# Recurrent layers of a four-layer block: the scale-and-add inputs of the first mixing and of the feed-forward moved from VectorE to ScalarE and GpSimd, with a new priority table

**Profiler page.** How to read it: one execution, slowest core, us unless ns; L and a number is a source line. 1 busy time by engine, 2 the same in 40 slices (tenths; PEclk the granted TensorE clock), 3 DMA queues, 4 the chain that set the end, 5 groups by cost and what they waited for, 6 DMA issues and landing times.

```text
span 3131.2 us, 37100 instructions
## 1 busy us (share of the span) xinstructions
PE 2914.7 (93%) x14360; PEld 2231.4 (71%) x14360; DVE 1751.2 (56%) x3448; ACT 1209.0 (39%) x2736; POOL 752.4 (24%) x364
## 2 busy tenths in 40 slices
PE   8988998998997899999999999999999899999899
PEld 4533444443443698888888888888888788888788
DVE  1138868488894355455565465565465565464442
ACT  1122323222233244445444344444454354353432
POOL 0026646365553111211211111211111111111010
PEclk9988899998998899999999999999999999999999
DMA  4311011020112000101110111110111110110110
GB/s 191 153 53 41 27 52 41 27 73 8 41 54 107 14 28 28 54 28 50 58 41 28 41 41 48 60 41 28 41 41 47 61 41 28 41 41 28 41 43 35
DMA packets 33086, 152.41 MB, mean 49 GB/s; under 512 B 5696, under 2 KB 14912, under 8 KB 18448
## 3 DMA queue, kind: packets, MB, share of 16 engines
q1 hardware_dynamic: 32912, 150.04, 13.8%
HBM read 148.06 MB, written 1.84 MB: 48 GB/s over the span
## 4 chain that ended last, share of the span: by engine, by line
PE 75%; DVE 14%; ACT 7%; issue 3%; DMA 1%; POOL 1%; SPq 0%; ACTq 0%; DVEq 0%; POOLq 0%
PE ps L1040 18%; PE ps L1134 13%; PE ps L1247 5%; PE ps L1249 5%; PE ps L1248 5%; PE ps L1267 3%; PE ps L1265 3%; PE ps L1266 3%; PE ps L1302 3%; DVE scratch L1918 3%; ACT w_hi L1344 2%; PE ps L1174 2%; PE ps L1289 2%; PE ps L1214 2%; DVE pt L951 2%
## 5 line engine op out<-in xcount | busy, mean ns | idle before, releaser
L951 POOL TENSOR_TENSOR w_lo<-raw,w_hi 128x2048 fp32r<-128x2048 f32 (+1 forms) x72 | 313.4, 4352 | 1744.5 <-ACT w_hi L1344 1744.5
L1265 PE MATMUL ps<-ctx_hi,w_hi 128*128 128x376 f32 x1024 | 348.9, 341 | 3.2 <-DVE q_lo L1685 3.2
L1266 PE MATMUL ps<-ctx_lo,w_hi 128*128 128x376 f32 x1024 | 344.2, 336 | 0.0
L1267 PE MATMUL ps<-ctx_hi,w_lo 128*128 128x376 f32 x1024 | 343.6, 336 | 0.0
L1247 PE MATMUL ps<-w_hi,ctx_hi 128*128 128x512 f32 (+1 forms) x768 | 308.0, 401 | 9.1 <-DVE ctx_lo L951 5.5
L1985 POOL TENSOR_TENSOR buf<-buf,r 128x896 f32<-128x896 f32 x128 | 270.3, 2113 | 179.8 <-DVE buf L1833 152.6
L1625 ACT ACTIVATE scratch<-ps,soft 112x376 f32<-112x376 f32 x256 | 147.0, 574 | 407.1 <-DVE soft L1914 406.6
L1248 PE MATMUL ps<-w_lo,ctx_hi 128*128 128x512 f32 (+1 forms) x768 | 304.0, 396 | 0.0
L1249 PE MATMUL ps<-w_hi,ctx_lo 128*128 128x512 f32 (+1 forms) x768 | 303.3, 395 | 0.0
L1833 DVE TENSOR_TENSOR_SCAN buf<-w,ps 128x448 f32<-128x448 f32 x256 | 269.0, 1073 | 9.3 <-PE ps L1214 4.0
L1302 PE MATMUL ps<-pt,v_hi 128*128 128x224 f32 (+1 forms) x768 | 219.0, 320 | 58.7 <-DVE pt L951 58.7
(11 more groups left out here) (277 smaller groups left out, 6132.2 us busy)
## 6 DMA issues: line engine op xcount, KB each, us to landing
raw<-weights SPq DMA_DIRECT2D x72, 1024.0 KB, 4.8
plain<-weights SPq DMA_DIRECT2D x40, 1024.0 KB, 4.8
ctx_raw<-ctxT SPq DMA_DIRECT2D x48, 188.0 KB, 2.4
r<-ctxT SPq DMA_DIRECT2D x3, 752.0 KB, 7.0
k<-ctxT SPq DMA_DIRECT2D x3, 752.0 KB, 9.8
w<-ctxT SPq DMA_DIRECT2D x3, 752.0 KB, 12.5
v<-ctxT SPq DMA_DIRECT2D x3, 752.0 KB, 15.2
x<-xT SPq DMA_DIRECT2D x2, 896.0 KB, 13.8
```

The costliest lines, as they stand in the source:

```text
L951: return e.tensor_tensor(dst, src, hi.bitcast(F32), ALU.subtract)
L1265: e.matmul(ps[:, bank, 0:SP], hi, ctx_pair[0][:, bb, ct, :], start=ct == 0, stop=False)
L1266: e.matmul(ps[:, bank, 0:SP], hi, ctx_pair[1][:, bb, ct, :], start=False, stop=False)
L1267: m = e.matmul(ps[:, bank, 0:SP], lo, ctx_pair[0][:, bb, ct, :], start=False, stop=ct == CT - 1)
```

**Starting point.**

| | us |
|---|---|
| time, median of 3 runs | 3129.46 |
| the profiled execution's own time | 3133.02 |
| its span in the profile | 3131.2 |
| TensorE busy | 2914.7 (93%) |
| VectorE busy | 1751.2 (56%) |
| ScalarE busy | 1209.0 (39%) |
| GpSimd busy | 752.4 (24%) |

**Reference program.**

```python
xa = _ln(x, ln1_w, ln1_b)
sx = concat([state[:, i0 + 1][:, None], xa[:, :-1]], axis=1) - xa
xxx = xa + sx * maa_x                         # first mixing input
t = tanh(xxx @ maa_w1).reshape(B, L, 5, -1)
m = einsum('blfd,fdc->blfc', t, maa_w2)       # five mixes: w, k, v, r, g
xw = xa + sx * (maa_w + mw)                   # and so for k, v, r, g
w = exp(-exp(time_decay + tanh(xw @ decay_w1) @ decay_w2))
r, k, v = xr @ Wr.T, xk @ Wk.T, xv @ Wv.T
g = silu(xg @ Wg.T)
# scan over time, per head: out = r (u * k v^T + s);  s = k v^T + w * s
y = group_norm(outs) * gn_w + gn_b
x = x + y * g @ Wo.T
xc = _ln(x, ln2_w, ln2_b)
sxc = concat([state[:, i0][:, None], xc[:, :-1]], axis=1) - xc
xk2 = xc + sxc * fmaa_k                       # feed-forward inputs
xr2 = xc + sxc * fmaa_r
rr = sigmoid(xr2 @ fWr.T)
kk = square(relu(xk2 @ fWk.T))
x = x + rr * (kk @ fWv.T)
```

**Change tried.** The scale-and-add of `r_xxx` and `r_ffn` on VectorE is split in two: ScalarE writes `sx * scale` to the same buffer (`r_xxx_scaled`, `r_ffn_scaled`), and GpSimd adds the normalised rows in place. The shifted difference of the next norm waits for ScalarE's last scaled tile where before no such wait stood in the code (VectorE ran both in order). The table `URGENT` of the scheduler is replaced as a whole, so the order of the recurrent pieces changes on all engines. Nothing else differs; the cross-attention layers are ordered as before.

```diff
-        xxx = chain([work("DVE", 0.9, "r_xxx", *at, ct, after=[sx[ct], *own_done[-1:]]) for ct in range(CT)])
+        xxx = chain([work("ACT", 0.6, "r_xxx_scaled", *at, ct, after=[sx[ct], *own_done[-1:]]) for ct in range(CT)])
+        xxx = chain([work("POOL", 1.06, "r_xxx", *at, ct, after=[xxx[ct]]) for ct in range(CT)])
...
-        fk = chain([work("DVE", 0.9, "r_ffn", *at, "fk", ct, after=[sx[ct]]) for ct in range(CT)])
-        fr = chain([work("DVE", 0.9, "r_ffn", *at, "fr", ct, after=[sx[ct], fk[-1]]) for ct in range(CT)])
+        fk = chain([work("ACT", 0.6, "r_ffn_scaled", *at, "fk", ct, after=[sx[ct]]) for ct in range(CT)])
+        fr = chain([work("ACT", 0.6, "r_ffn_scaled", *at, "fr", ct, after=[sx[ct], fk[-1]]) for ct in range(CT)])
+        fk = chain([work("POOL", 1.06, "r_ffn", *at, "fk", ct, after=[fk[ct]]) for ct in range(CT)])
+        fr = chain([work("POOL", 1.06, "r_ffn", *at, "fr", ct, after=[fr[ct], fk[-1]]) for ct in range(CT)])
...
-URGENT = {"r_gather": -1.9, "w_hi": -16.9, "plain_weights": 2.2, "r_dec": 6.5, "r_normed": -0.3, "r_sq": -3.2,
-          "r_inv": 3.7, "r_hidden": -0.5, "r_mean": -0.2, "r_spread": 3.0, "r_start": -2.6, "r_mix": 0.3,
-          "r_wide": 0.5, "r_gn": -1.1, "r_centred": -2.3, "r_centre": 3.0}
+URGENT = {"r_mix": 0.4, "r_dev": 3.9, "r_dec": -2.6, "w_lo_first": 5.6, "r_std": 1.8, "r_stdy": 3.7,
+          "r_own_value": -4.3, "r_sq": 2.9, "r_y": -1.9, "r_mean": -0.6, "r_start": 2.3, "r_gn": -1.7,
+          "r_gate": 1.4, "r_tanh": 2.4, "r_hidden": -1.3, "w_hi": -1.7, "r_ffn_scaled": -5.7, "r_var": 1.9,
+          "w_load": -0.2, "r_wide": -2.3}
...
+            def r_xxx_scaled(layer, hf, ct):
+                n = HALVES.index((layer, hf))
+                if n:
+                    q.wait_ge(*PROD.at(("R", *HALVES[n - 1], "g"), CT - 1))
+                q.wait_ge(*SX.at(("ln1", layer, hf), ct))
+                e.activation(tmp_b[:, ct, :], sx[:, ct, :], ACT.Copy, scale=V(layer, "maa_x", ct)).then_inc(*XXX_SCALED.mark(layer, hf, ct))
+
+            def r_ffn_scaled(layer, hf, name, ct):
+                dst = ks[hf] if name == "fk" else rs[hf]
+                q.wait_ge(*SX.at(("ln2", layer, hf), ct))
+                e.activation(dst[:, ct, :], sx[:, ct, :], ACT.Copy,
+                             scale=V(layer, "fmaa_" + name[1], ct)).then_inc(*FFN_SCALED.mark(layer, hf, name, ct))
...
-            def r_xxx(layer, hf, ct):
-                n = HALVES.index((layer, hf))
-                if n:
-                    q.wait_ge(*PROD.at(("R", *HALVES[n - 1], "g"), CT - 1))
-                q.wait_ge(*SX.at(("ln1", layer, hf), ct))
-                e.scalar_tensor_tensor(seq(tmp_b[:, ct, :]), seq(sx[:, ct, :]), V(layer, "maa_x", ct), xa_now[:, ct, :, :],
-                                       ALU.mult, ALU.add).then_inc(*XXX.mark(layer, hf, ct))
...
-            def r_ffn(layer, hf, name, ct):
-                dst = ks[hf] if name == "fk" else rs[hf]
-                q.wait_ge(*SX.at(("ln2", layer, hf), ct))
-                e.scalar_tensor_tensor(seq(dst[:, ct, :]), seq(sx[:, ct, :]), V(layer, "fmaa_" + name[1], ct),
-                                       xa_now[:, ct, :, :], ALU.mult, ALU.add).then_inc(*FFN.mark(layer, hf, name, ct))
...
-                if n and NORM_ORDER[n - 1][0] == "ln1":
-                    q.wait_ge(*MIXED.at(*NORM_ORDER[n - 1][1:], "g", CT - 1))
+                if n:
+                    kind, *at = NORM_ORDER[n - 1]
+                    q.wait_ge(*(MIXED.at(*at, "g", CT - 1) if kind == "ln1" else FFN_SCALED.at(*at, "fr", CT - 1)))
...
+            def r_xxx(layer, hf, ct):
+                dst = seq(tmp_b[:, ct, :])
+                q.wait_ge(*XXX_SCALED.at(layer, hf, ct))
+                e.tensor_tensor(dst, dst, xa_now[:, ct, :, :], ALU.add).then_inc(*XXX.mark(layer, hf, ct))
+
+            def r_ffn(layer, hf, name, ct):
+                dst = seq((ks[hf] if name == "fk" else rs[hf])[:, ct, :])
+                q.wait_ge(*FFN_SCALED.at(layer, hf, name, ct))
+                e.tensor_tensor(dst, dst, xa_now[:, ct, :, :], ALU.add).then_inc(*FFN.mark(layer, hf, name, ct))
```

More of the change, by code:

```diff
@@ L716, in build @@
         BONUS = event("bonus_ready")
+        XXX_SCALED, FFN_SCALED = event("mix_input_scaled"), event("ffn_input_scaled")
         TANH, EXPD, DECAY = event("tanh"), event("decay_exp"), event("decay_ready")
@@ L728, in build @@
         CEN, INV, NORMED = event("centred"), event("inverse_std"), event("normalised")
-        XXX, MIXED = event("mix_input"), event("mixed")
+        MIXED = event("mixed")
         ZERO = event("decay_zeroed")
@@ L732, in build @@
         GATED = event("y_scaled")
-        FFN, KK = event("ffn_input"), event("kk_scaled")
+        KK = event("kk_scaled")
         KV_LO, PT_LO, MAX3, NEG3, INV3, PROB3 = event("tile_lo"), event("probs_lo"), event("max"), event("neg_max"), event("inverse"), event("prob")
@@ L741, in build @@
         GATE = event("y_gated")
+        XXX, FFN = event("mix_input"), event("ffn_input")
         SX, OWN, X_SET_P = event("shifted"), event("own"), event("x_updated_last")
@@ L1650, in scalar @@
             does = {f.__name__: f for f in (weights, linear, linear_by_input, score0, turn0, norm_a, norm_m, norm_b, norm_c, split_rows, barrier, r_sq, r_std,
-                                            r_state, r_aff, r_hi, r_take, r_bonus, r_tanh, r_tanh2, r_decay, r_start, r_centred, r_stdy, r_gn,
+                                            r_state, r_aff, r_hi, r_take, r_xxx_scaled, r_ffn_scaled, r_bonus, r_tanh, r_tanh2, r_decay, r_start, r_centred, r_stdy, r_gn,
                                             split_ctx, ctx_next, bias_rows, bias_slots, value, key, score, turn, weigh)}
@@ L1936, in vector @@
             does = {f.__name__: f for f in (weights, linear, linear_by_input, score0, weigh0, norm_a, norm_b, norm_c, split_rows, barrier, r_cen, r_inv, r_normed,
-                                            r_lo, r_xxx, r_mixed, r_vlo, r_own_v, r_kv, r_scan, r_y, r_invy, r_gated, r_add,
-                                            r_ffn, r_fv, split_ctx, ctx_next, bias_rows, bias_slots, value, key, score, turn, weigh)}
+                                            r_lo, r_mixed, r_vlo, r_own_v, r_kv, r_scan, r_y, r_invy, r_gated, r_add,
+                                            r_fv, split_ctx, ctx_next, bias_rows, bias_slots, value, key, score, turn, weigh)}
             q.wait_ge(*FIRST.at("ones"))
@@ L1995, in barrier @@
                 barrier_waits(q, place)
-            does = {f.__name__: f for f in (weights, r_mixx, r_shift, r_own_value, r_fv_add, r_recv, r_gate, barrier)}
+            does = {f.__name__: f for f in (weights, r_mixx, r_xxx, r_ffn, r_shift, r_own_value, r_fv_add, r_recv, r_gate, barrier)}
             q.wait_ge(*FIRST.at("ones"))
```

**After the run.** The kernel needs nearly the same time, 0.37% less.

The kernel after takes 3116.16 us (median of 11 runs), the kernel before in the same session 3126.73 us: ratio 0.9963, 95% interval 0.9953 to 0.9973, so 10.6 us or 0.37% faster. The profiled execution after took 3117.14 us with a span of 3115.1 us.

The account below looks back on a forecast made before the run. TensorE was taken to bound the kernel, with VectorE's scans setting the pace in the recurrent part. Gain 21 less 6 us for the longer way gave 15 us less, 3115 us, 8 in 10 between 3093 and 3139.

Parts of the forecast that it names:

- 55.6 us come off VectorE: In the recurrent part, the change takes 23.4 + 19.3 + 12.9 = 55.6 us of work off VectorE.
- A quarter to a half of it lies on the path, 14 to 28 us: In the scans, only part of VectorE's 55.6 us relief shortens the kernel: 14 to 28 us; elsewhere TensorE has other work.
- GpSimd gains 50.6 us, ScalarE 28: Added work: 48 adds of 1.054 us on GpSimd, 50.6 us, and some 28 us on ScalarE.
- 6 us lost on the longer way at norms that stand bare: Norm to first product: about 3 us longer at each of 8 norms, mostly covered; 6 us charged for two or three.
- At the last norm: Last norm: four scale-and-adds already took 8.71 us beside GpSimd's work, so little is lost there.
- The new table counts as nothing either way: The scheduler's new priority table reorders everything; its effect was counted as nothing, gain or loss.
- The strongest other side, GpSimd's products and adds standing in front of one another, 3147 us: At 8 norms, TensorE held up 4 us more each, clock low: about 3147 us; slower by over 0.3% given 0.19.

**Why the prediction was right, and where a step of it failed.**

The forecast was 3115 us with a range of 3093 to 3139 and faster the likeliest; 3116.2 us was measured. The main cause is the one it named: VectorE's time stood ahead of TensorE in the scans, and the move freed it. With the order of every other instruction held as in the kernel after, putting the 48 scale-and-adds back on VectorE cost 19 us (3135.2 us), and TensorE's wait for the scans rose from 15.4 to 30.7 us; with 48 idle instructions on VectorE that nobody waits for it rose to 31.6 us, and the time to 3143.4 us. But one step was wrong, and that the sum came out is partly luck. Starting from the order of before, by the ratios: the move without GpSimd's adds takes 17 us off, the adds cost 29 us in that order, and the order of the kernel after takes 24 us off again, in all 12 us less. The forecast charged 6 us for the second of these and nothing for the third, and the two nearly met.

- *55.6 us come off VectorE.* Measured 53.4 us. The work itself is less: one scale-and-add of 128 x 448 took 0.65 us where nothing disturbed it, and 1.48 us in the mean of the 16 that made the first feed-forward input. Each of the 48 that took over 0.7 us had an instruction of GpSimd beside it in the trace. In the kernel before the slowest one ran beside a 4.87 us subtraction on GpSimd (first of these rows: duration ns min/median/max in the stretch 984 to 999 us; then GpSimd's subtraction from the timeline):

```profile
L1863 DVE SCALAR_TENSOR_TENSOR k<-sx,vec,xa x4: 1336/1349/4910, 988.8 to 992.6; 128x448 f32<-128x448 f32 x4
...
992.12 4.87 POOL L951 TENSOR_TENSOR w_lo<-raw,w_hi 128x2048 fp32r<-128x2048 f32 x1
```

  It took 4.91 us and began at 992.6 us, half a microsecond after GpSimd. So of the 55.6 us some 31 (48 x 0.65) are work and some 24 are waiting beside GpSimd, and both leave VectorE with the move. The Trainium skill, "SBUF — State Buffer", section "Who interferes with whom", says that a VectorE instruction with two SBUF inputs contends with a GpSimd instruction that reads SBUF. It calls their shared port pair an exclusive lock and says that the order of issue decides who blocks; the trace agrees, as the VectorE instruction began second and ended 0.5 us after the subtraction's end.

- *A quarter to a half of it lies on the path, 14 to 28 us.* The forecast's net was 15 us, with 6 us charged for the longer way. In the order of the kernel after, the move is worth 19 us net, a third of the 55.6: right there. It is not so in every order, as the same move costs 12 us in that of before.

- *GpSimd gains 50.6 us, ScalarE 28.* The adds took 50.4 us, but GpSimd's total rose by only 38.1 us. Of the 12.3 us between them 7.7 are other work that VectorE no longer stretches: the 32 shifted differences went from 1.06 to 0.93 us each, the 128 products of the scan turns from 2.11 to 2.08 us. ScalarE gained 33.3 us; its half takes 0.66 us, and the forecast's 28 us had no row of the trace behind it.

- *6 us lost on the longer way at norms that stand bare.* TensorE's waits for the first feed-forward inputs were 16.7 us where they had been 14.2, and for the mixing input 4.6 us where 4.1 (the first mixing product starts on the first of its four tiles, a feed-forward product needs all four): 3.0 us in all. Against the same order with the scale-and-adds on VectorE (12.5 and 4.1 us) it is 4.7 us. At the last norm the forecast said that little is lost. In fact the wait there grew by 3.3 us, from 11.5 to 14.8: a 4.51 us subtraction of weights stands in GpSimd's order between the first shifted difference and the first add, as the timeline of the kernel after shows, so the stall beside such a subtraction moved from VectorE to GpSimd:

```profile
970.72 4.51 POOL L957 TENSOR_TENSOR w_lo<-raw,w_hi 128x2048 fp32r<-128x2048 f32 x1 [0.80 <-ACT w_hi L1350]
...
975.18 1.05 POOL L1981 TENSOR_TENSOR k<-k,xa 128x448 f32<-128x448 f32 x1
976.19 1.82 POOL L1971 TENSOR_TENSOR sx<-xa 128x448 f32<-128x448 f32 x2
...
982.18 2.58 PE L1140 MATMUL ps<-k,plain 128*128 128x448 f32 x3 [14.80 <-POOL k L1981]
```

- *The new table counts as nothing either way.* This step failed. In the order of before, the move costs 12 us (3140.8 us; ratio 1.0038). The new table without the move costs 19 us (3147.7 us, ratio 1.0060). With the move and the old table, the scheduler's rebuilt lists give 3122.1 us, and with the new table 3116.2 us, by ratios 0.9981 and 0.9963. So of the 24 us between the old order and that of the kernel after, some 18 come from lists that the scheduler rebuilds with the moved pieces in them and some 6 from the new table. The order decides whether the freed time is kept.

- *The strongest other side, GpSimd's products and adds standing in front of one another, 3147 us.* That they get in one another's way was real: it is what happens in the old order, at 3141 us, and without the adds that order took 3110.9 us. But the forecast put the hold-up at the norms, 4 us more at each of 8, and it was not there: the waits for the feed-forward and mixing inputs were 19.4 us in the old order with the move, and 18.3 before. It was at GpSimd's products of the scan turns, 27.3 us, where it was 13.6 before and 8.2 in the kernel after, and the granted clock from 130 to 1060 us was 0.90 for 0.91. An order made with the adds in it is what kept this away. In the kernel after GpSimd runs the same stretch of adds and scan products without a gap:

```profile
454.70 1.05 POOL L1981 TENSOR_TENSOR r<-r,xa 128x448 f32<-128x448 f32 x1
455.72 2.08 POOL L2001 TENSOR_TENSOR buf<-buf,r 128x896 f32<-128x896 f32 x1
457.76 1.05 POOL L1981 TENSOR_TENSOR r<-r,xa 128x448 f32<-128x448 f32 x1
458.77 2.09 POOL L2001 TENSOR_TENSOR buf<-buf,r 128x896 f32<-128x896 f32 x1
460.81 1.06 POOL L1981 TENSOR_TENSOR r<-r,xa 128x448 f32<-128x448 f32 x1
```

What stays open: which entries of the table give its 6 us, and what the adds cost GpSimd in the new order; neither was tried. The order in which the move is worth 19 us was made for the moved work, and how much of the 19 us is an order that suits the work on VectorE badly is open too. The division of the 29 us between the adds in GpSimd's order and the longer way of the inputs was not parted either. That the 2.7 us of the profiled spans that lie after the recurrent part belong to the change was not tested either.

**What to carry to other kernels.**

Moving work off a busy engine in a kernel with a fixed order is two changes: the time that it frees, and the places where the moved pieces stand in the other engines' orders. Price the second as well, by what waits behind each new piece, and let the scheduler rebuild the order rather than put the new pieces where the old one stood: here the same move made the kernel 19 us faster in one order and 12 us slower in another. Where the donor and the receiver slow each other, count the donor's measured time (0.8 to 1.5 us in the mean), not that of an undisturbed instruction (0.65 us), and expect the receiver's other work to speed up.

**What the hardware showed that was not expected.**

An idle scale-and-add on VectorE that nobody waits for cost more than its length. Put into the kernel after, 48 of them with an undisturbed 0.60 us took 62.6 us, drew GpSimd's adds from 1.05 to as much as 1.44 us, and cost the kernel 27 us. The Trainium skill, "Perfetto Trace Analysis", section "Optimizing Scalar/DVE Operations", warns that shifting work between VectorE and GpSimd may not help as they share a read port. Here, with half of the work going to ScalarE, it helped by 19 us in the order of the kernel after and cost 12 us in that of before. It helped there though GpSimd's add (1.05 us) is longer than VectorE's whole scale-and-add undisturbed (0.65 us).
